# Moving two shared feed-forwards of a fused attention and mixture-of-experts layer out of its last stage

## The edit

`LATE` goes from 5 to 3: blocks 12, 13 and 15 remain in stage 3. The feed-forward of block 10 is spread over steps 12 to 15, two pairs in each (`SPARE`). Steps 16 and 17 become a straight list, written out for each engine, with the down product of block 10, the whole feed-forward of block 11 (its rows read back from DRAM, `RELOADED`) and that of block 14 (rows turned a second time, `AGAIN`, the end of its down product between the first experts' transposes). The 16 output blocks are now normalized in four groups of 3, 6, 6 and 1 instead of six of 2, 4, 4, 4, 1 and 1. To make room, the queries by head `QM` are kept once and not twice, so the copies of the next block wait for this block's energies, and `x1t` gets a tile of its own with two buffers.

```diff
-LATE = 5
+LATE = 3
-FIRST_LATE = B - 1 - LATE
+DIRECT = 10
...
-        QM = sb("QM", [P, 2, 2, 2, 2, 4, P])
+        QM = sb("QM", [P, 2, 2, 2, 4, P])
...
-        x1t = flat(QM)[:, 60 * P:64 * P].rearrange("p (c d) -> p c d", c=NC)
+        x1t = sb("x1t", [P, 2, NC, D])
...
+        def spare_turn(b, k):
+
+            return 2 * (b - DIRECT - 2) + k
...
         def late(i):
 
-            return B - 1 if i == LATE - 1 else FIRST_LATE + i
+            return (B - 4, B - 3, B - 1)[i]
...
-        JOBS = [[(m, False) for m in EARLY_SUMS[0:2]]]
+        JOBS = [[(m, False) for m in EARLY_SUMS[0:3]]]
...
-            JOBS.append([(late(g - 1), True)] + [(m, False) for m in EARLY_SUMS[3 * g - 1:3 * g + 2]])
+            JOBS.append([(late(g - 1), True)] + [(m, False) for m in EARLY_SUMS[5 * g - 2:5 * g + 3]])
...
                     need(sp, v_qk, 4 * b + 6)
-                    need(sp, pe_E, 8 * b)
                     for g2 in (0, 1):
+                        need(sp, pe_E, 8 * b + 4 * g2 + 4)
...
                 part(3, 1)
+                if no_ffn(b):
+                    shared_pair(spare_turn(b, 0), SPARE)
+                    shared_pair(spare_turn(b, 1), SPARE)
...
+            attend(B - 1, 1, 3, 0)
+            attend(B - 1, 1, 3, 1)
+            turn_x1(B, 0)
+            project_out(B)
+            pe.wait_ge(v_h, 8 * RELOADED)
+            spread_down(SPARE, (0, 1))
+            logits(B)
+            pe.wait_ge(m_x1[1], 16)
+            turn_again(0, x1t[:, 1])
+            spread_down(SPARE, (2, 3))
+            positions(B)
+            for f in range(6):
+                spread_pair(RELOADED, f)
+            turn_x1(B + 1, 1)
+            spread_pair(RELOADED, 6)
+            spread_pair(RELOADED, 7)
+            logits(B + 1)
+            spread_down(RELOADED, (0, 1))
+            positions(B + 1)
+            turn_again(1, x1[:, 0])
+            spread_down(RELOADED, (2, 3))
+            for f in range(8):
+                spread_pair(AGAIN, f)
+            spread_down(AGAIN, (0, 1))
...
+            scale_x1(B - 1, 0)
+            gate_norm(B)
+            centre(B)
+            copy_logits(B)
+            two_best(B)
+            choices(B, 0)
+            rows_lo(RELOADED)
+            dve.wait_ge(m_x1[0], 16)
+            shared_add(SPARE, x1t[:, 0])
+            add_input(B)
+            spread_hidden(RELOADED, 0)
+            second_moments(B)
+            spread_hidden(RELOADED, 1)
+            mean_square(B)
+            spread_hidden(RELOADED, 2)
+            read_positions(B)
+            slots(B, 0)
+            spread_hidden(RELOADED, 3)
+            spread_hidden(RELOADED, 4)
+            scale_x1(B, 1)
+            spread_hidden(RELOADED, 5)
+            spread_hidden(RELOADED, 6)
+            spread_hidden(RELOADED, 7)
+            copy_logits(B + 1)
+            two_best(B + 1)
+            choices(B + 1, 1)
+            read_positions(B + 1)
+            slots(B + 1, 1)
+            rows_lo(AGAIN)
+            shared_add(RELOADED, x1t[:, 1])
+            for f in range(8):
+                spread_hidden(AGAIN, f)
...
                 if e == 0:
-                    turn_rows(0, 0, (0, 1, 2))
+                    turn_rows(0, 0, (0, 1))
+                    spread_down(AGAIN, (2,))
+                    turn_rows(0, 0, (2,))
+                    spread_down(AGAIN, (3,))
```

More of the change, by code:

```diff
@@ L242, in within, with stage1 @@
             return lo <= b <= hi
-        def stage1(eng, step):
-            for b in range(-1, B + 2):
+        def stage1(eng, step, blocks=range(-1, B)):
+            for b in blocks:
                 step(b, b % 2)
         def shared_turn(b):
-            if 2 <= b < FIRST_LATE + 2:
+            if 2 <= b < DIRECT + 2:
                 return b - 2
             return None
-        TILES_B, TILES_B1, TILES_END = (0, 1), (2, 3), (4, 5, 6, 7)
+        def spare_turn(b, k):
+            return 2 * (b - DIRECT - 2) + k
         def no_ffn(b):
-            return FIRST_LATE + 2 <= b < B
+            return DIRECT + 2 <= b < B
         def position_bank(b):
@@ L330, in step, with keep_sum @@
                     sp.dma_start(xin[:, par], x_v[b + 2]).then_inc(ld_x, 16)
-                if (FIRST_LATE + 2 <= b < B or b == B + 1):
+                if no_ffn(b) or b == B + 1:
                     need(sp, v_x1, 4 * (b - 1))
[L334 to L338, removed]
+                    sp.dma_start(sum_b[b - 2].rearrange("p (c d) -> p c d", c=NC), x1[:, par, :, 0:D]).then_inc(sp_x1b, 16)
+                    if b < DIRECT + 4:
+                        sp.wait_ge(sp_x1b, rows_stored(b))
+                        sp.dma_start(x1t[:, par].rearrange("p c d -> p (c d)"), sum_b[b - 2]).then_inc(m_x1[par], 16)
+                    else:
+                        n = [late(i) for i in range(LATE)].index(b - 2)
+                        sp.dma_start(x1_d[n].rearrange("p (c d) -> p c d", c=NC), x1[:, par, :, 0:D]).then_inc(sp_x1b, 16)
+                        sp.wait_ge(sp_x1b, rows_stored(b))
+                def keep_sum(q, m):
                     need(sp, v_xs, q + 1)
-                    sp.dma_start(sum_b[b - 3], xs[:, 1 - par].rearrange("p c d -> p (c d)")).then_inc(sp_x1, 16)
+                    sp.dma_start(sum_b[m], xs[:, q % 2].rearrange("p c d -> p (c d)")).then_inc(sp_x1, 16)
                     need(sp, sp_x1, 16 * (q + 1))
@@ L358, in step @@
                     load_weights(0, 0)
+                    keep_sum(SPARE, DIRECT)
                 if b == B + 1:
+                    keep_sum(RELOADED, DIRECT + 1)
                     sp.wait_ge(g_sc, P * (B + 1))
                     load_rows(0, 0)
[L362 to L368, removed]
+                    sp.wait_ge(e_ldx, 16)
+                    load_rows(1, 1)
+                    keep_sum(AGAIN, B - 2)
+            stage1(sp, step, range(-1, B + 2))
             def step(e, par):
@@ L509, in step @@
                                              oob_is_err=False).then_inc(g_sc, 16)
-            stage1(gp, step)
+            stage1(gp, step, range(-1, B + 2))
             gp.wait_ge(pe_vg, 2 * B)
@@ L653, in step, with second_choice @@
                 shared_silu(b, 6)
[L654 to L659, removed]
+                if no_ffn(b):
+                    shared_silu(b, spare_turn(b, 0), SPARE)
+                    shared_silu(b, spare_turn(b, 1), SPARE)
+                if within(b, 2, B - 1):
+                    second_choice(b, par)
                 shared_silu(b, 7)
-                if b >= B:
-                    for f in (TILES_B, TILES_END)[b - B]:
-                        shared_silu(b, f, EARLY - 1)
+            def second_choice(b, par):
+                need(act, v_gap, b - 1)
+                a.activation(x1[:, par, :, D + 2], gapr[:], ACT.Tanh, scale=0.5).then_inc(a_tw, 1)
             def vp_view(par, c):
@@ L669, in _, with spread_silu @@
             stage1(act, step)
+            def spread_silu(r, f):
+                n = 8 * r + f
+                need(act, pe_gt, n + 1)
+                need(act, v_h, n - 1)
+                a.activation(sf[:, f % 2], (GB[:], EB2[:, 0])[f % 2], ACT.Silu).then_inc(a_sf, 1)
+            copy_out(B - 1, 3, 1)
+            act.wait_ge(pe_x1T, B - 1)
+            a.activation(x1T[:], PB[1][:], ACT.Copy).then_inc(a_x1T, 1)
+            act.wait_ge(pe_again, 1)
+            act.wait_ge(pe_up, 8 * RELOADED)
+            a.activation(xhi[:, 1], OB[:], ACT.Copy).then_inc(a_x1h, 1)
+            second_choice(B, 0)
+            for f in range(6):
+                spread_silu(RELOADED, f)
+            act.wait_ge(pe_x1T, B)
+            a.activation(x1T[:], PB[1][:], ACT.Copy).then_inc(a_x1T, 1)
+            spread_silu(RELOADED, 6)
+            spread_silu(RELOADED, 7)
+            second_choice(B + 1, 1)
+            act.wait_ge(pe_again, 2)
+            act.wait_ge(pe_up, 8 * AGAIN)
+            a.activation(xhi[:, 1], OB[:], ACT.Copy).then_inc(a_x1h, 1)
+            for f in range(8):
+                spread_silu(AGAIN, f)
             def split_late(r, n):
@@ L733, in group @@
                     shared_silu(f)
-                    if g > 0:
-                        normed(n - 1 + f // 4, (f % 4,))
+                    if g > 0 and f in (0, 1):
+                        normed(n - 1, (2 * f, 2 * f + 1))
+                    if g > 0 and f in (3, 4):
+                        normed(n, (2 * f - 6, 2 * f - 5))
+                    if g > 0 and f in (5, 6):
+                        normed(n + 1, (2 * f - 10, 2 * f - 9))
                 if within(g, 0, LATE - 2):
                     split_late(r + 1, g + 2)
[L738 to L742, removed]
+                for k in (range(n, n + 2) if g == 0 else range(n + 2, n + (5 if g < LATE - 1 else 6))):
+                    normed(k)
             stage3(act, group)
@@ L813, in mask, with shared_add @@
                                         ALU.mult).then_inc(v_S, 1)
[L815 to L821, removed]
+            def shared_add(q, rows):
```

(170 more changed lines are left out.)

209 lines of the change are left out of this document (84 added, 125 removed).

## What the kernel has to compute

```python
energy = jnp.einsum('bhnd,bhmd->bhnm', q, k) * mask
out = jnp.einsum('bhnm,bhmd->bhnd', energy, v) ...
out = (out @ Wo) * jax.nn.sigmoid(x @ G1 @ G2)          # then layer norm with gamma, beta
x = _layernorm(x + out)
...
logits = xn @ router_w.T                                # xn: x with RMS norm
topk_p, topk_i = jax.lax.top_k(jax.nn.softmax(logits), 2)
# each expert takes the first 1280 rows that chose it, in the order of the rows
gate = jax.nn.silu(jnp.einsum('ech,ehi->eci', xg, rg))
eout = jnp.einsum('eci,eih->ech', gate * jnp.einsum('ech,ehi->eci', xg, ru), rd)
routed = jnp.zeros_like(xf).at[dispatch.reshape(-1)].add(contrib.reshape(-1, h))
shared = jax.nn.silu(x @ sg) * (x @ su) @ sd            # 128 -> 1024 -> 128
x = _layernorm(x + shared + routed)
```

## Where the time went without the edit

| | before |
|---|---|
| time, median of 3 runs | 989.05 us (986.72 to 989.71) |
| time of the profiled execution | 985.05 us |
| its span | 983.3 us |
| TensorE matmul, busy | 915.9 us (93%) |
| VectorE, busy | 566.2 us (58%) |
| ScalarE, busy | 303.1 us (31%) |
| GpSimd, busy | 381.1 us (39%) |
| mean granted TensorE clock | 0.952 |

### One profiled run, no edit

How to read it: one execution, slowest core, us unless ns; L and a number is a source line. 1 busy time by engine, 2 the same in 40 slices (tenths; PEclk the granted TensorE clock), 3 DMA queues, 4 the chain that set the end, 5 groups by cost and what they waited for, 6 DMA issues and landing times. The chain is left out here.

```text
span 983.3 us, 25364 instructions
## 1 busy us (share of the span) xinstructions
PE 915.9 (93%) x10102; PEld 749.4 (76%) x10102; DVE 566.2 (58%) x1851; ACT 303.1 (31%) x643; POOL 381.1 (39%) x362
## 2 busy tenths in 40 slices
PE   4998999999999999999999899758999999999996
PEld 3676787877778788777778666646999999988885
DVE  5465847566584756657575767743444444435652
ACT  6222323223231323223232212112333333235563
POOL 4004233140413224041322443354587887771220
PEclk8797999999999999999999978759999999999998
DMA  4413111020111102021121212103345554344331
GB/s 117 146 37 128 35 34 45 25 54 24 54 24 45 43 26 54 25 57 22 42 52 37 58 46 48 34 23 109 77 87 99 88 91 62 38 43 133 108 107 33
DMA packets 74197, 59.21 MB, mean 60 GB/s; under 512 B 10147, under 2 KB 64218, under 8 KB 74080
## 3 DMA queue, kind: packets, MB, share of 16 engines
q1 hardware_dynamic: 57312, 41.58, 15.3%
q0 software_dynamic: 16768, 16.01, 9.1%
HBM read 23.47 MB, written 28.89 MB: 53 GB/s over the span
## 5 line engine op out<-in xcount | busy, mean ns | idle before, releaser
L507 POOL DMA_INDIRECT dispatched_rows<-x,slot x128 | 126.2, 986 | 60.6 <-issue 39.5
L534 POOL DMA_INDIRECT summed_rows<-VP,goal_i x80 | 123.7, 1546 | 46.7 <-DVE VP L1030 24.0
L806 DVE TENSOR_TENSOR EM<-energy_banks,causal 128x512 f32<-128x512 f32 x128 | 87.6, 684 | 41.0 <-PE energy_banks L1152 41.0
L479 POOL TENSOR_TENSOR rr<-vq,minus_half 128x8 f32<-128x8 f32 x16 | 26.2, 1638 | 214.9 <-DVE vq L949 214.9
L1113 PE MATMUL bank<-xgT_hi,ws_hi 128*128 128x512 f32 x216 | 97.5, 451 | 10.6 <-DVE he L832 8.4
L832 DVE TENSOR_TENSOR he<-sf,bank 128x512 f32<-128x512 f32 x88 | 60.4, 686 | 81.2 <-PE bank L1115 63.2
L592 ACT ACTIVATE sf<-bank 128x512 f32<-128x512 f32 x88 | 52.6, 598 | 145.2 <-PE bank L1115 144.7
L1171 PEld LDWEIGHTS bank<-VP,Kt 64*128 64x128 f32 x448 | 61.4, 196 | 39.5 <-issue 37.4
L1227 PE MATMUL bank<-sd_s,he 128*128 128x128 f32 x704 | 84.2, 278 | 6.1 <-DVE he L832 6.1
L1115 PE MATMUL bank<-xgT_hi,ws_lo 128*128 128x512 f32 x216 | 87.5, 405 | 0.0
L1114 PE MATMUL bank<-xgT_lo,ws_hi 128*128 128x512 f32 x216 | 87.5, 405 | 0.0
(11 more groups left out here) (180 smaller groups left out, 1760.5 us busy)
## 6 DMA issues: line engine op xcount, KB each, us to landing
QM<-QT SPq DMA_DIRECT2D x256, 32.0 KB, 2.0
dispatched_rows<-empty POOLq DMA_DIRECT2D x8, 655.0 KB
QM<-dispatched_rows SPq DMA_DIRECT2D x8, 655.0 KB, 5.7
xin<-in_x SPq DMA_DIRECT2D x16, 256.0 KB, 3.0
QM<-summed_rows SPq DMA_DIRECT2D x16, 256.0 KB, 2.8
out_x<-QM SPq DMA_DIRECT2D x16, 256.0 KB, 2.3
summed_rows<-empty SPq DMA_DIRECT2D x11, 256.0 KB, 2.0
dispatched_rows<-x,slot POOLq DMA_INDIRECT x128
```

What stands on the lines that cost most here:

```text
L507: g.indirect_dma_start(out=xg_d, out_offset=bass.IndirectOffsetOnAxis(ap=slot[:, par, j:j + 1], axis=0), in_=x1[:, par, j % NC, :], in_off ...
L534: g.indirect_dma_start(out=sum_d, out_offset=bass.IndirectOffsetOnAxis(ap=goal_i[:, par, t:t + 1], axis=0), in_=ye[:, par, t, :], in_offse ...
L806: v.tensor_tensor(EM[:, c % 2, i], EB2[:, i].rearrange("p (h n) -> p h n", h=8), causal[:].unsqueeze(1).broadcast_to([P, 8, T]), ALU.mult) ...
```

## Timing with the edit

Faster: a run takes 2.7% less time than it did.

| | before | after |
|---|---|---|
| time, median of 4 runs each | 989.38 us (986.72 to 995.06) | 961.60 us (961.25 to 974.58) |
| ratio | | 0.9733, 95% interval 0.9678 to 0.9787 |
| span of the profiled execution | 983.3 us | 959.5 us |
| TensorE matmul, busy | 915.9 us (93%) | 911.3 us (95%) |
| VectorE, busy | 566.2 us | 565.2 us |

The account below looks back on a forecast made before the run. The prediction took stage 3 as bound by TensorE and the end of stage 1 as partly idle or at reduced clock; -37 in stage 3 and +14 in stage 1 gave -23, so 966 us, range 956 to 979.

Parts of the forecast that it names:

- Stage 3 shrinks by 40 us, less some 3 for its fuller groups: Stage 3: two fewer late feed-forwards save 40 us, six output blocks cost perhaps 1 us more per group: -37 us.
- The four steps without a feed-forward grow by 5 us for 11 us of pairs: Steps 12 to 15, already 92% busy on TensorE, grow by about 5 us for 11.4 us of block 10's pairs.
- The written-out end grows by 9 us: End of stage 1: some 25 us more matmuls make it 9 us longer, the last scatter hidden behind block 14.
- The single copy of the queries by head costs nothing: Attention steps: no cost, as its first half is free after the second quarter, its second needed only mid next step.
- The strongest way to a slower kernel: Stage 1's end hides none of 37 us, loads and stores limit stage 3: 1001 us; slower by over 0.3%: chance 0.05.

## Afterwards

### Why the prediction was right in its sum, and which term missed

The kernel went from 989.4 to 961.6 us; 966 had been forecast, with a range of 956 to 979. The main cause is a change of price for two shared feed-forwards. In stage 3 TensorE sets the pace and each cost 20 us of it; at the end of stage 1 and beside the last blocks' attention TensorE had waits and half-clock stretches that took most of the same matmuls in. Last expert and stage 3 together went from 144.2 to 104.8 us, while the end of stage 1 took 50.4 us with 307 matmul instructions where it had taken 50.7 with 155.

**Stage 3 shrinks by 40 us, less some 3 for its fuller groups.** Right in kind, and a little too careful: the trace shows -39.4. The fuller groups cost under 1 us and not 3: a group with six output blocks took 20.7 us against 20.0 with four. VectorE was busy 14.8 us of it and ScalarE 15.4 (12.3 and 12.1 before), close to the 16 and 15 that had been estimated, so TensorE still set the pace.

**The four steps without a feed-forward grow by 5 us for 11 us of pairs.** Right within the scatter: two traces of the same program show +9.5 and +3.1, the first with about 14 us of half clock in step 12 that the second has not, and two traces of close variants show +5.3 and +6.3 (one with the split of block 10's rows a little later in step 12, one with other products left out behind these steps). The reason held: with 48 useless matmuls at the same place and nothing else changed, the kernel before took 0.9985 of its time (0.9942 to 1.0029), and these steps took 106.4 us against 106.3, at a clock of 0.95 against 0.88. The real pairs cost a little more than such matmuls, and their activations and products on ScalarE and VectorE come with them; how much of the price is theirs was not isolated. In a variant of the changed kernel with the pairs taken out of these steps again, the steps were no shorter, 110.8 us.

**The written-out end grows by 9 us.** This term was mis-sized. It measured -0.3 us, and +2.2 in the first expert, where the last half of block 14's down product now stands; so 2 and not 9. The prediction reckoned that the new pairs would stand between the pieces of the routing and hold it up, and put 9 us for some 25 us of matmuls. In fact this stretch had room for them all. Its first 23 us, up to the turn of block 15's rows, are set by the scatter on GpSimd and the routing on VectorE: with block 11's products left out but for a remainder, some 17 us of matmuls, that part took 23.8 us against 23.3, and the whole stretch 49.5 against 50.4, since waits and half clock took the place of the work. Behind the turn the changed kernel took 27.1 us against 29.6, with more matmuls but at full clock and not at 0.80. TensorE's idle time in the whole stretch went from 17.7 us (50.70 less 32.98 busy; the largest single wait was 7.8 us for VectorE) to 2.3, and the clock from 0.71 to 0.97.

**The single copy of the queries by head costs nothing.** The traces bear it out: TensorE waited for a copy of the queries once in the whole execution, 2.2 us before and 2.2 after. The changed kernel's first trace was 4.2 us late at the start of these steps, with the clock at half until 49 us from the start against 35, but the same event lay between 521.3 and 528.3 us in six traces with the single copy, and at 524.1 and 528.3 in two with the double one. The Trainium skill, in "TensorE: Matmul & The Clock Gate", under "What's actually happening", says that the moment at which the clock rises differs from run to run, since the chip's watching does not begin anew with the kernel, and puts this at about half a microsecond. These traces agree that the moment moves, but by far more: the kernel before rose to full clock at 35 us, and the same kernel with useless matmuls added only from step 12 on at 49 us. Why it moves so far is not shown.

**The sum.** -37 + 5 + 9 = -23 had been forecast, that is 966 us. The first pair of traces has +4.2 + 9.5 - 0.3 + 2.2 - 39.4 = -23.8, the second trace of the changed kernel, of 952.2 us, -31.1. In the first pair the overestimate of the end was covered by half-clock time that belongs to no term, at the start and in step 12, so that the total of the traces fits better than the parts; that much of it is luck.

**The strongest way to a slower kernel had been named as 1001 us: the moved 37 us of matmuls paid in full, and stage 3 bound by its loads and stores.** Neither came. The first half does exist if the place is badly chosen: with block 10's eight pairs gathered at the end of stage 1 that stretch took 65.7 us in place of 50.4, and the kernel 970.9 us.

What stays open: how much of the 27 us is filled waits and how much the higher clock, since the same matmuls did both. The new grouping of stage 3 and the single copy were not run alone. The time lost to a clock below full, worked out as span times one less the mean clock, is 47 us before and 34 and 23 us in the two traces after.

### What to carry to other kernels

Price a movable piece of work by the stage it leaves and the stage it enters: where TensorE sets the pace it costs all of its time, and between the steps of a chain on other engines it may cost nothing. Test a gap before filling it with real work by putting in matmuls that nobody reads; here that took five lines, and its 106.4 us against 106.3 said that the place was free. Real work may cost a little more, as it brings work for other engines: here the four steps grew by 3 to 9 us. A gap has a size: the same end of stage 1 took some 22 us of matmuls for nothing, which left TensorE 2.3 us idle there, and with 11 us more put into it, it took 15 us longer.

### What the runs showed of the hardware

Two executions of one program differed by 20 us (949.2 to 969.6) with mean granted clocks of 0.981 and 0.956. The half-clock spells fall at other places from run to run: one trace has 14 us of half clock in step 12 and another of the same program has none, with the same 1.3 us wait ahead of it. So the spell of one trace is no proof of what caused it.

At the start of the kernel TensorE was busy without a gap from 35 to 49 us in two traces of programs that are the same up to step 12. In one it was granted 0.99 of full speed and issued 258 matmuls, in the other 0.50, its lower level, and 177.

Less work for TensorE did not mean less busy time or less time. In steps 12 to 15 it was busy 99.8 us in all with the pairs at a clock of 1.00, and 116.4 us with their products shortened, at 0.74. What lowered the clock there, the missing work or the waits that the shortened products made, was not isolated.
